# A cross-attention and routed-expert kernel: residual on VectorE, norms in halves, other slots for the last groups, a last pass with a buffer for each group

### Which function is being tuned?

```python
def reference(x, ctx, ...):
    # 16 heads of 8, causal softmax attention to the context
    x = x + attention(_layernorm(x), ctx, ctx, Wq, bq, Wk, bk, Wv, bv, Wo, bo)
    # routed experts: E = 8, TOP_K = 2, hidden width 256
    n = _layernorm(x)
    z = (n - mu(n)) * rsqrt(var(n) + 1e-5) * ln_g + ln_b
    probs = softmax(z @ rW + rb)
    topv, topi = top_k(probs, 2)
    w = topv / max(sum(topv), 1e-8)
    return n + sum_e w_e * (gelu(z @ W1[e] + b1[e]) @ W2[e] + b2[e])
```

### Which lines change?

The residual moves from ScalarE to VectorE and the copy of the normed rows from ScalarE to GpSimd. Both norms run in two halves, in slots of their own. The last three groups get slots of their own, and the last four put two list DMAs in a slot. In the last pass every group has a buffer, made of two tiles that are no longer used; the first result of each group is loaded by SyncE's queue and the second by ScalarE's; VectorE alone adds, both times into the residual's own tile; and the stores alternate between the queues.

```diff
@@ -43,16 +43,49 @@
     ST_LAG, PV_LAG = 6, 8
     SHIFT_ROW, ST_ROWS = 96, 116
     MASKED_BY_ACT = (0, 1, 2, 3)
-    AT = {"x stats": -21, "x var": -19, "x scalars": -18, "xn": -17, "cT": -16, "k": -15, "k low": -14, "xT": -13,
-          "q": -12, "q low": -11, "v": -7, "add bias": 12, "sums 0": 22, "sums 1": 24, "den 0": 23, "den 1": 25,
-          "den 2": 26, "den 3": 27, "norm 0": 26, "norm 1": 28, "O": 30, "x2": 31, "x2 stats": 33, "x2 var": 34,
-          "scalars": 35, "zn": 39, "twice": 40, "residual": 41, "zT": 43, "logits": 45, "shift": 45, "exp": 45,
-          "weights": 46, "first": 51, "second": 53, "weigh": 54, "place": 57, "placed": 57, "list": 60}
-    LAST_SLOT = (G - 1) * UNITS + AT["list"] + 2 * BG
+    USUAL = {"x stats": -21, "x var": -19, "x scalars": -18, "xn 0": -17, "xn 1": -16, "cT": -16, "k": -15,
+             "k low": -14, "xT": -13, "q": -12, "q low": -11, "v": -7, "add bias": 12, "sums 0": 22, "sums 1": 24,
+             "den 0": 23, "den 1": 25, "den 2": 26, "den 3": 27, "norm 0": 26, "norm 1": 28, "O": 30, "x2": 31,
+             "x2 stats": 33, "x2 var": 34, "scalars": 35, "zn 0": 39, "zn 1": 41, "residual 0": 41,
+             "residual 1": 42, "zT": 43, "twice": 44, "logits": 45, "shift": 45, "exp": 45, "weights": 46,
+             "first": 51, "second": 53, "weigh": 54, "place": 57, "placed": 57, "list": 60}
+    THIRD_LAST = {"weights": 126, "first": 130, "second": 131, "weigh": 132, "place": 133, "placed": 133,
+                  "list": 134}
+
+    SECOND_LAST = {"x2 stats": 128, "x2 var": 129, "scalars": 129, "zn 0": 131, "zn 1": 132, "residual 0": 132,
+                   "residual 1": 133, "zT": 133, "twice": 134, "logits": 134, "shift": 134, "exp": 134,
+                   "weights": 135, "first": 136, "second": 137, "weigh": 138, "place": 139, "placed": 139,
+                   "list": 140}
+    LAST = {"sums 0": 134, "den 0": 134, "den 1": 135, "norm 0": 135, "sums 1": 136, "den 2": 136, "den 3": 136,
+            "norm 1": 136, "O": 137, "x2": 137, "x2 stats": 137, "x2 var": 137, "scalars": 138, "zn 0": 140,
+            "zn 1": 140, "zT": 141, "logits": 142, "shift": 142, "exp": 142, "weights": 143, "first": 143,
+            "second": 144, "weigh": 144, "twice": 145, "place": 145, "placed": 145, "residual 0": 146,
+            "residual 1": 146, "list": 146}
+    LAST_SLOT = LAST["list"] + BG
+
+    def slot_of(what, g):
+
+        if g == G - 3 and what in THIRD_LAST:
+            return THIRD_LAST[what]
+        if g == G - 2 and what in SECOND_LAST:
+            return SECOND_LAST[what]
+        if g == G - 1 and what in LAST:
+            return LAST[what]
+        return g * UNITS + USUAL[what]
...
-        return [g for g in range(first, G) if g * UNITS + AT[what] == s]
+        return [g for g in range(first, G) if slot_of(what, g) == s]
+
+    def rows_due(s):
+
+
+        found = []
+        for g in range(G):
+            a_slot = 2 if g >= G - 4 else 1
+            n = (s - slot_of("list", g)) * a_slot
+            found += [(g, (n + m) // BG, (n + m) % BG) for m in range(a_slot) if 0 <= n < 2 * BG]
+        return found
...
-        y_back = [v_all[0:T, p * 2 * BG * C:(p + 1) * 2 * BG * C].rearrange("t (k n) -> t k n", k=2) for p in range(3)]
+
+        k_room = k_blk[0:T].rearrange("t n j c -> t (n j c)").bitcast(F32)
+        y_back = [(v_all[0:T, :] if g % 2 == 0 else k_room)[:, g // 2 * 2 * BG * C:(g // 2 + 1) * 2 * BG * C
+                                                           ].rearrange("t (k n) -> t k n", k=2) for g in range(G)]
...
-        y_loaded = [sem(f"y_loaded{p}") for p in range(3)]
+        y_loaded = [[sem(f"y_loaded{g}_{k}") for k in range(2)] for g in range(G)]
         y_added, out_summed = sem("y_added"), sem("out_summed")
-        out_stored = [sem(f"out_stored{p}") for p in range(3)]
+        out_stored = sem("out_stored")
...
+        def load_back(eng, g, k):
+
+
+            if g == 0:
+                for p in range(YBUF):
+                    eng.wait_ge(y_scattered[p], len(range(p, TILES, YBUF)) * HALVES * 16)
+            eng.dma_start(y_back[g][:, k].rearrange("t (b c) -> t b c", b=BG), y_back_rows[k][:, BG * g:BG * g + BG]
+                          ).then_inc(y_loaded[g][k], 16)
+
+        def store(eng, g):
+
+            eng.wait_ge(out_summed, g + 1)
+            eng.dma_start(out[g * BG:g * BG + BG].rearrange("b t c -> t b c"), x_all[:, BG * g:BG * g + BG]
+                          ).then_inc(out_stored, 16)
 
...
             for g in range(G):
-                wait(sp, out_stored[g % 3], g // 3 * 16)
-                for k in range(2):
-                    sp.dma_start(y_back[g % 3][:, k].rearrange("t (b c) -> t b c", b=BG),
-                                 y_back_rows[k][:, BG * g:BG * g + BG]).then_inc(y_loaded[g % 3], 16)
+                load_back(sp, g, 0)
+            for g in range(1, G, 2):
+                store(sp, g)
...
-            def apply_first(g):
+            def apply_first(g, half):
 
                 act.wait_ge(ln1_step, g * LN1_STEPS + LN1_STEPS)
                 wait(act, spare_filled, spare_number("xT", g - 1))
-                for b in range(BG):
+                for b in (2 * half, 2 * half + 1):
                     last = nc.scalar.activation(xn[:, b], x_all[:, BG * g + b], ACT.Identity,
...
+                if half:
+                    last.then_inc(xn_ready, 1)
+
+            def second_norm(g, half):
 
                 act.wait_ge(ln2_step, g * LN2_STEPS + LN2_STEPS)
                 wait(act, listed[g % 2], g // 2 * 2 * BG * 16)
-                for b in range(BG):
+                for b in (2 * half, 2 * half + 1):
                     last = nc.scalar.activation(rows_out[:, g % 2, 0, b, 0:C], x2[:, b], ACT.Identity,
                                                 bias=ln2[:, 10, b:b + 1], scale=ln2[:, 6, b:b + 1])
-                last.then_inc(zn_ready, 1)
-
-            def write_twice(g):
-
-                act.wait_ge(zn_ready, g + 1)
-                nc.scalar.copy(rows_out[:, g % 2, 1, :, 0:C], rows_out[:, g % 2, 0, :, 0:C]).then_inc(zn_twice, 1)
-
-            def residual(g):
-
-                for b in range(BG):
-                    last = nc.scalar.activation(x_all[:, BG * g + b], x2[:, b], ACT.Identity,
-                                                bias=ln2[:, 9, b:b + 1], scale=ln2[:, 7, b:b + 1])
-                last.then_inc(res_ready, 1)
+                if half:
+                    last.then_inc(zn_ready, 1)
...
+                for half in range(2):
+                    for g in due(s, f"xn {half}", 2):
+                        apply_first(g, half)
+                    for g in due(s, f"zn {half}"):
+                        second_norm(g, half)
...
+                load_back(act, g, 1)
+            for g in range(0, G, 2):
+                store(act, g)
+            act.wait_ge(out_stored, G * 16)
...
+            def residual(g, half):
+
+                dve.wait_ge(ln2_step, g * LN2_STEPS + LN2_STEPS)
+                for b in (2 * half, 2 * half + 1):
+                    last = nc.vector.tensor_scalar(x_all[:, BG * g + b], x2[:, b], ln2[:, 7, b:b + 1],
+                                                   ln2[:, 9, b:b + 1], ALU.mult, ALU.add)
+                if half:
+                    last.then_inc(res_ready, 1)
...
+                for half in range(2):
+                    for g in due(s, f"residual {half}"):
+                        residual(g, half)
...
-                dve.wait_ge(y_loaded[g % 3], (g // 3 + 1) * 32)
-                back = y_back[g % 3]
-                nc.vector.tensor_tensor(back[:, 0], back[:, 0], back[:, 1], ALU.add).then_inc(y_added, 1)
-                if g % 2 == 0:
-                    dve.wait_ge(y_added, g + 1)
-                    wait(dve, out_summed, g)
-                    nc.vector.tensor_tensor(back[:, 1], back[:, 0],
-                                            x_all[:, BG * g:BG * g + BG].rearrange("t b c -> t (b c)"), ALU.add
-                                            ).then_inc(out_summed, 1)
-
+                rows = x_all[:, BG * g:BG * g + BG].rearrange("t b c -> t (b c)")
+                dve.wait_ge(y_loaded[g][0], 16)
+                nc.vector.tensor_tensor(rows, rows, y_back[g][:, 0], ALU.add).then_inc(y_added, 1)
+                dve.wait_ge(y_loaded[g][1], 16)
+                dve.wait_ge(y_added, g + 1)
+                nc.vector.tensor_tensor(rows, rows, y_back[g][:, 1], ALU.add).then_inc(out_summed, 1)
...
+            def write_twice(g):
+
+                pool.wait_ge(zn_ready, g + 1)
+                pool.tensor_copy(rows_out[:, g % 2, 1, :, 0:C], rows_out[:, g % 2, 0, :, 0:C]).then_inc(zn_twice, 1)
...
-                for g in range(G):
-                    n = s - g * UNITS - AT["list"]
-                    if 0 <= n < 2 * BG:
-                        list_row(g, n // BG, n % BG)
+                for g in due(s, "twice"):
+                    write_twice(g)
```

(46 more changed lines are left out.)

### What does the profiler show before the change?

How to read it: one execution, slowest core, us unless ns; L and a number is a source line. 1 busy time by engine, 2 the same in 40 slices (tenths; PEclk the granted TensorE clock), 3 DMA queues, 4 the chain that set the end, 5 groups by cost and what they waited for, 6 DMA issues and landing times.

```text
span 442.3 us, 9998 instructions
## 1 busy us (share of the span) xinstructions
PE 298.7 (68%) x3288; PEld 212.1 (48%) x3288; DVE 241.2 (55%) x726; ACT 241.4 (55%) x567; POOL 220.0 (50%) x328
## 2 busy tenths in 40 slices
PE   2218999888988979989989993030599998830000
PEld 1114666566656656666565663020388886620000
DVE  3403647656777786776868774446155664420321
ACT  2106888797896887967867844130366665500000
POOL 7891010233307628438357386766067777774121
PEclk9999999999999999989999896555599999985555
DMA  3498788995985967938746010011233433311552
GB/s 89 145 225 215 220 201 276 233 302 151 240 255 125 273 176 176 270 86 218 219 123 185 4 40 15 24 38 34 67 87 102 110 106 106 91 37 28 179 158 81
DMA packets 61667, 63.17 MB, mean 143 GB/s; under 512 B 9792, under 2 KB 58436, under 8 KB 61616
## 3 DMA queue, kind: packets, MB, share of 16 engines
q1 hardware_dynamic: 52518, 53.93, 45.7%
q0 software_dynamic: 5120, 6.69, 5.1%
q10 hardware_dynamic: 3978, 1.91, 1.5%
HBM read 40.00 MB, written 23.40 MB: 143 GB/s over the span
## 4 chain that ended last, share of the span: by engine, by line
POOL 27%; issue 24%; DMA 17%; PE 17%; DVE 5%; SPq 4%; ACT 3%; DVEq 1%; POOLq 0%; ACTq 0%
POOL z_list L1162 14%; DMA z_in<-z_list 4%; POOL y_list L1202 3%; DMA v_all<-y_list 3%; PE ps L449 2%; PE ps L540 2%; PE ps L389 2%; DMA y_list<-y_out,y_at 2%; PE ps L552 2%; DMA out<-v_all 2%; DMA q_split<-q_part 2%; POOL ln L1129 2%; POOL ln L1137 2%; DMA q_rows<-q_split 1%; POOL x_all L1169 1%
## 5 line engine op out<-in xcount | busy, mean ns | idle before, releaser
L767 DVE TENSOR_REDUCE maxima<-ps 100x4 fp32r<-100x400 f32 x128 | 72.8, 569 | 60.2 <-PE ps L389 57.2
L611 ACT ACTIVATE probs<-ps 100x400 f32<-100x400 f32 x128 | 64.5, 504 | 35.6 <-PE ps L433 34.8
L1162 POOL DMA_INDIRECT z_list<-rows_out,row_at x64 | 64.4, 1007 | 21.1 <-issue 18.1
L389 PE MATMUL ps<-k_blk,q_rows 128*100 128x400 f32 x128 | 56.3, 440 | 14.4 <-ACT ps L605 13.1
L605 ACT COPY ps<-causal 100x400 f32<-100x400 f32 x126 | 63.2, 501 | 2.6 <-DVE maxima L767 2.5
L1176 POOL TENSOR_TENSOR attn_t<-nd,r_den 128x200 f32<-128x200 f32 x16 | 9.8, 613 | 85.4 <-DVE r_den L785 85.3
L449 PE MATMUL ps<-probs,v_all 100*32 100x100 f32 x1024 | 48.7, 262 | 0.0
L430 PE MATMUL ps<-shifts,picks 116*100 116x400 f32 x128 | 48.1, 376 | 0.0
L449 PE MATMUL ps<-probs,den_mask 100*32 100x100 f32 x1024 | 45.6, 250 | 0.0
L433 PE MATMUL ps<-q_blk,k_rows 128*100 128x400 f32 x128 | 44.9, 351 | 0.0
L700 ACT ACTIVATE z_cols<-ps,cols 128x256 f32<-128x256 f32 x32 | 18.1, 564 | 46.1 <-PE ps L532 46.1
(11 more groups left out here) (181 smaller groups left out, 552.9 us busy)
## 6 DMA issues: line engine op xcount, KB each, us to landing
k_split<-k_part SPq DMA_DIRECT2D x32, 200.0 KB, 4.5
q_split<-q_part SPq DMA_DIRECT2D x32, 200.0 KB, 3.1
k_blk<-k_split SPq DMA_DIRECT2D x64, 100.0 KB, 3.2
q_rows<-q_split SPq DMA_DIRECT2D x16, 400.0 KB, 4.4
q_blk<-q_split SPq DMA_DIRECT2D x64, 100.0 KB, 2.6
k_rows<-k_split SPq DMA_DIRECT2D x16, 400.0 KB, 4.7
z_in<-z_list SPq DMA_DIRECT2D x32, 132.0 KB
v_all<-y_list SPq DMA_DIRECT2D x16, 200.0 KB
```

Source lines behind the costliest of these rows:

```text
L389: nc.tensor.matmul(bank, q_rows[:, n, b * T:(b + 1) * T], k_blk[:, n, :, b * T:(b + 1) * T], start=False, stop=True, skip_group_check=True ...
L611: nc.scalar.activation(probs[:, s % 4].rearrange("p j t -> p (j t)"), ps[0:T, BANK_ST + s % 2, 0:NT], ACT.Exp).then_inc(exped, 1)
L767: nc.vector.tensor_reduce(maxima[:, N % 2, at:at + HS], ps[0:T, BANK_S + s % 2, 0:NT].rearrange("p (j t) -> p j t", j=HS), AX_X, ALU.max). ...
L1162: pool.indirect_dma_start(z_list, bass.IndirectOffsetOnAxis(row_at[:, BG * k + b:BG * k + b + 1], 0), rows_out[:, g % 2, k, b], None).then ...
```

### What were the times without the change?

| what | us |
|---|---|
| median of 3 runs (lowest, highest) | 447.94 (447.08, 450.14) |
| the profiled execution | 444.1 |
| its span | 442.3 |
| ScalarE residual, L647, 32 of 0.499 | 13.2 busy |
| ScalarE second norm, L635, 32 of 0.482 | 13.1 busy |
| ScalarE copy for the second entry of a row, L642, 8 of 0.613 | 4.9 busy |
| TensorE score matmuls, L389, idle ended by ScalarE | 13.1 |
| GpSimd second scalars of a group, L1129 to L1149, from 263.00 | 4.6 |
| GpSimd addition of a group's size, L1169, one | 1.27 |
| GpSimd list DMAs, L1162, 64 of 1.007 | 64.4 busy |

### What did the forecast say?

The prediction had TensorE lead attention, GpSimd set the end from 252 to 310 us, and loads wait for stores in the last pass. 447.9 - 12 - 3 + 3 = 436 us, 8 in 10 between 429 and 441.5.

### Did it help?

New time over old: 0.9604, so faster.

| what | before | after |
|---|---|---|
| median, us (lowest, highest; 4 runs each) | 447.51 (447.05, 450.14) | 430.59 (428.11, 431.94) |
| ratio, 95% interval | | 0.9604 (0.9546 to 0.9662) |
| the profiled execution, us | 444.1 | 430.35 |
| its span, us | 442.3 | 428.4 |

The change saves 16.9 us by the medians and 13.9 us by the two profiled spans; the profiled execution of before was itself 3.4 us quicker than its median.

What follows compares the result with a forecast made beforehand.

Steps and rivals of the forecast that it cites:

- The last pass: Last pass, 406 to 443 us: a buffer for each group ends loads' waits for stores; 12 us off.
- transfers at full share: Last pass: 4.9 MB moved at 309 GB/s, the rate reckoned for full DMA share, some 16 us of traffic.
- The attention stage: 60 to 268 us, TensorE leading: ScalarE loses 2.6 us of residuals and copy per group; 3 us off.
- TensorE's 13.1 us of waits for ScalarE: Score matmuls wait only 13.1 us for ScalarE in the whole attention span, so 3 us was taken off.
- The tail with the last lists: 252 to 310 us, GpSimd setting the end: added copy, later list and later last-group attention; 3 us added.
- the list that was to start near 272.4: Tail: third-last group's list, behind the second-last group's copy, would start no sooner than before (271.81).
- The gap before the last list: Tail, on GpSimd: the gap of 2.65 us before the last list stays.
- The strongest way to the other side: Last pass, held by many small pieces, gives only 4 us, attention nothing, ScalarE's wait adds 8 on the tail: 452 us.

### Why the prediction held, and where a step of it failed

The kernel went from 447.51 to 430.59 us. The main cause is the last pass: with a buffer for each group it takes 23.5 us instead of 36.0, and put alone into the kernel before it brought the time from 445.86 to 435.30 us. The second cause is that ScalarE's side work no longer stands as blocks in the attention loop. With both norms and the residual in one block each again, and nothing else undone, the kernel took 440.02 us instead of 430.59, and the loop 179.6 us instead of 170.3.

Here the loop runs from GpSimd's first attention multiplication of group 0 to its last of group 6, the tail from there to the start of the last list DMA, and the last pass from its first load to the end.

The forecast was 436 us, with 429 to 441.5 as range, from 12 us off in the last pass, 3 off in the attention stage and 3 more in the tail. The result lies in the range, 5.4 us below the sum. The profiled spans place 1.9 us of that: the last pass gave 0.5 more, the tail cost 0.5 less, the loop gave 3.7 more, and a start that was 2.8 us later took some back. That start is not shown to come from the change, for with the last pass alone changed it was 2.2 us later too. Another 3.0 us is the distance between the medians' difference and the spans', and stays open.

The last pass, forecast 12 us: held, 12.5 by the spans. Its main reason held as well. Three buffers had made loads wait for stores: SyncE's queue, which issued the loads, waited five times and 16.3 us in all for stores to land, and VectorE up to 4.55 us at a time for a load. The row of the kernel before (us in total, times, longest):

```profile
SPq L371 <- DMA out<-v_all: 16.3, 5, 6.6
```

After the change the sixteen additions run from 409.0 to 421.6, and the forecast had them end at 422 to 424. But it had the additions set that end, once the first load was in, and the trace doesn't bear this out. The additions need 11.1 of the 12.6 us; the last load but one is issued at 408.23 and lands only at 420.12, and the addition that needs it begins 0.02 us later. These are pieces of the changed kernel's chain of waits:

```profile
408.23 11.89 DMA k_blk<-y_list
...
420.14 0.70 DVE x_all L1067
```

So loads and additions end together, and after the last addition the stores take another 6.8 us. That the end came as forecast is partly luck: transfers at full share had been put at 16 us and take about 20, from 407 to 427. The second queue is a small part of it: with all loads on one queue and all stores on the other the kernel took 430.23 us. The Trainium skill, in "DMA: Bandwidth & Descriptors", section "Issuing engines are not separate DMA queues", says that transfers run on the same 16 DMA engines whoever starts them, and that starting them from several engines saves only the time to start them. The trace agrees: on one queue the loads were all issued 8.6 us after the first began, on two 3.8, and the pass took 24.9 us against 23.5. Whether the buffers would do as well with part of the additions on GpSimd, as before, wasn't tried.

The attention stage, forecast 3 us from taking 2.6 us a group off ScalarE: this step failed, in its size and in its reason. The loop from group 0 to group 6 gained 6.7 us in the traces of before and after, and 9.3 against the one with the last pass alone. The 2.6 us were too much to begin with: four residuals on end take 1.65 us, for they overlap, so the relief is 2.3 us. And the moves between engines had no part in the gain. With the residual and the copy put back on ScalarE the kernel took 427.85 us and the loop 169.9; with the moves kept but the norms and the residual in one block each it took 440.02, and the loop 179.6. What the runs show to count is that ScalarE's side work is spread, so that masks and exponentials come between its pieces. The four second norms took 1.64 us on end, the copy 0.61 and the residual 1.67 soon after. With these back in blocks on ScalarE, and only the first norm halved, the kernel took 434.89 us against 427.85; by the ratios to the kernel before, timed beside each, that is 4.9 us, at the edge of the noise, but the loop took 178.8 us against 169.9. Spreading also put these pieces into other slots, so the length of a stretch and its place were not told apart, and a kernel with only the first norm in one block wasn't run.

TensorE's 13.1 us of waits for ScalarE were read as room for 3 us only. They fell to 4.1, which is more than the whole gain of the loop: in both profiles the mean granted clock was 0.98, and TensorE's idle time in the loop went from 17.7 to 10.3 us. With the residual and copy back on ScalarE these waits were 7.1, so the moves did spare TensorE some waiting, but it didn't show in the time.

A second cost stands in no row of waits: after some stalls the granted clock fell from 1.00 to 0.50, which is 1.2 GHz, for 3 to 7 us, and the same matmuls took longer. Between the two kernels that differ only in how second norm, copy and residual are spread (434.89 and 427.85 us) TensorE's idle time differs by 3.3 us and its busy time by 5.6, at mean clocks of 0.95 with four falls and 1.00 with none. The stalls were of two kinds. In the kernel before, in the one with the last pass alone and in the one with only the first norm halved, all ten falls followed a block of four second norms on ScalarE, with a wait of 0.65 to 0.70 us for its mask. In the changed kernel both falls followed a wait of 0.64 us for VectorE, ahead of the router's matmuls, and so did three of the six in the kernel of 440.02 us, after 0.72 to 0.86; two of its others followed a block of second norms and one a block of first norms. With the residual on ScalarE this wait was 0.3 us at most. So the moves seem to have traded one kind of stall for another; this is read from one profile of each kernel, and no run isolates it. A fall in the changed kernel, with TensorE's wait and the windows around it (columns: busy us of TensorE, its weight loads, VectorE, ScalarE and GpSimd, granted clock, DMA share, GB/s):

```profile
193.85 0.87 PE L457 MATMUL ps<-rw_sb,z_t 128*100 128x8 f32 x8 [0.64 <-DVE shifts L811]
```

```profile
192.00:194.00 2.00, 1.36 (x21) 0.65 (x20) 1.94 (x7) 1.24 (x3) 1.93 (x3) 1.00 0.06 19
194.00:196.00 2.00, 2.00 (x27) 1.43 (x27) 1.43 (x9) 0.80 (x3) 1.58 (x2) 0.79 0.00 0
196.00:198.00 2.00, 2.00 (x10) 1.95 (x10) 1.03 (x4) 0.21 (x1) 1.59 (x2) 0.50 0.78 202
```

"TensorE: Matmul & The Clock Gate" of the Trainium skill, section "HAM oscillation — how this bites in real kernels", describes matmul bursts split by waits for data after which each burst starts at half rate. The traces agree in part: here the waits are for another engine's work and last 0.6 to 1.3 us, and only some of them were followed by half rate.

The tail with the last lists, forecast 3 us longer: 2.5 us longer. The reasons were the copy on GpSimd's way to the lists, and a last group's attention that comes late because the second-last group's norm stands in ScalarE's order ahead of the last exponentials. Both were right in kind. ScalarE did wait 6.21 us for that group's scalars, as this timeline of the changed kernel shows (L685 is the norm, L660 the exponentials):

```profile
257.33 0.50 ACT L660 ACTIVATE probs<-ps 100x400 f32<-100x400 f32 x1 [0.51 <-PE ps L482]
264.05 0.88 ACT L685 ACTIVATE rows_out<-x,ln 100x128 f32<-100x128 f32 x2 [6.21 <-POOL ln L1188]
264.84 0.48 ACT L660 ACTIVATE probs<-ps 100x400 f32<-100x400 f32 x1
```

The last group's attention multiplications then fell between the pieces of the third-last group's list, which took 13.3 us instead of 10.2; the way to that list was 0.9 us shorter, and the rest of the tail within 0.2. The copy was sized at 1.2 us and took 0.61, and the list that was to start near 272.4 started at 267.07, mostly because the loop ended 3.8 us sooner. The closer slots neither gain nor lose in sum: with the usual slots the kernel took 428.82 us and the multiplications began at 262.98 instead of 271.56, but the next copy waited 1.41 us for ScalarE's norm, and the tail was 60.8 us against 60.5. The gap before the last list stayed as forecast: 2.65 us before, and 2.03 with the copy of 0.61 in it after.

The strongest way to the other side, a last pass that gains only 4 us beside 8 us more on the tail, did not happen in either part.

### What carries over to other kernels?

Where a pass loads, adds and stores, look whether its loads wait for the landing of old stores. If dead tiles can give every piece a buffer, the transfers run without a break, whichever queue carries what. In a loop that TensorE leads at 90% busy, try cutting an auxiliary engine's side work into short pieces and spreading them before moving them to another engine: here the spreading gave the gain and the moves none. The waits that a profile shows understate what a stall costs where the granted clock falls after it, and work moved to another engine can bring stalls of its own there. Moving events by 8.6 us, as the last groups' slots did here, need not move the end: follow the engine that sets the pace from mark to mark, for one wait may only take the place of another.

### What did the runs show of the hardware?

The 16 DMA engines' share and bandwidth in the last pass do not go together as the prediction reckoned: from 133 GB/s at a share of 0.43 it took 309 GB/s for full share. In the changed pass the rate was steady and below that: 249 to 256 GB/s at 0.65 to 0.66 from 409 to 419 us, while loads and stores ran together, and 216 or 217 at 0.72 once only stores were left. What held it there isn't shown. Two windows (columns: busy us of TensorE, its weight loads, VectorE, ScalarE and GpSimd, granted clock, DMA share, GB/s):

```profile
417.00:419.00 2.00, 0.00 (x0) 0.00 (x0) 1.78 (x3) 0.00 (x0) 0.00 (x0) 0.50 0.66 254
423.00:425.00 2.00, 0.00 (x0) 0.00 (x0) 0.00 (x0) 0.00 (x0) 0.00 (x0) 0.50 0.72 217
```

TensorE's granted clock fell in the middle of a loop in which it was busy nine tenths of the time. In the kernel with blocks and moves (440.02 us), it had been busy 0.67 us of 2 when the clock fell to 0.50. The stall behind this one is the first norm in one block (L675), for which the next score matmuls waited 1.33 us:

```profile
145.89 1.65 ACT L675 ACTIVATE xn<-x_all,ln 100x128 f32<-100x128 f32 x4 [1.21 <-POOL ln L1095]
...
147.97 0.65 PE L438 MATMUL ps<-k_blk,q_rows 128*100 128x400 f32 x1 [1.33 <-ACT ps L654]
```

In the last row of the windows it is back at 1.00:

```profile
146.00:148.00 2.00, 0.67 (x19) 0.36 (x17) 0.20 (x1) 2.00 (x6) 1.64 (x2) 0.99 1.07 270
148.00:150.00 2.00, 2.00 (x5) 1.31 (x5) 1.30 (x5) 1.62 (x4) 1.43 (x2) 0.50 1.08 190
150.00:152.00 2.00, 2.00 (x20) 1.11 (x20) 0.29 (x2) 0.99 (x2) 1.66 (x2) 0.66 1.09 216
152.00:154.00 2.00, 2.00 (x33) 1.38 (x36) 1.60 (x9) 1.77 (x4) 1.32 (x2) 1.00 1.16 295
```

A gap doesn't always bring a fall: in the kernel with the moves back on ScalarE, TensorE was busy 0.91 us of 2 and the clock stayed at 1.00:

```profile
188.00:190.00 2.00, 0.91 (x16) 0.61 (x9) 0.94 (x3) 2.00 (x7) 0.00 (x0) 1.00 1.01 250
190.00:192.00 2.00, 2.00 (x37) 1.41 (x39) 2.00 (x7) 2.00 (x6) 0.86 (x2) 1.00 0.10 32
```
